# A gate matmul of a recurrent step in four tiles of 32 array columns

## What was changed

One fp32 matmul of each step, that of h's chunk 1 into gate chunk 0, is replaced by four matmuls. Each uses 32 of its 128 weight columns, stands in 32 columns of the array, and writes 32 rows of the bank. The operands and the order of the work around it stay.

```diff
+                def gate_h_tiles(m, k):
+
+                    for j in range(NQ):
+                        rows = slice(j * P // NQ, (j + 1) * P // NQ)
+                        pe.matmul(pre_gate[n % 2][m][rows, s * B:(s + 1) * B],
+                                  wT[:, k, m * P + j * P // NQ:m * P + (j + 1) * P // NQ],
+                                  h_all[:, before, k, last, :], start=False, stop=False, skip_group_check=True,
+                                  tile_position=(0, j * P // NQ))
+
...
                 pe.wait_ge(h_made, 2 * t)
-                gate_h(0, wT[:, 1, :], h_all[:, before, 1, last, :])
+                gate_h_tiles(0, 1)
                 pe.wait_ge(lo_made, 2 * (t - 1) + 1)
```

## The program it belongs to

```python
def step(h, z_t):                                   # h: 32 x 256
    gate = jax.nn.sigmoid(h @ Wh.T + z_t @ Wz.T + b)
    h_new = jnp.tanh(h * leak + gate * z_t)
    return (h_new, h_new)
```

## Baseline

| | |
|---|---|
| time, median of 3 runs | 421.49 us (421.45 to 421.73) |
| the profiled execution: its own time, and its span | 421.7 us, 420.0 us |
| busy: PE, DVE, ACT | 98%, 87%, 69% of the span |
| granted TensorE clock | full in all 40 slices |
| mean of one MATMUL: fp16 h product, fp32 h product (two records each) | 178 ns, 284 ns |
| mean of one leak term (L770), one gate tanh (L634) | 253 ns, 182 ns |
| from 100 to 380 us, L634 waited for DVE L770 | 18.1 us in 67 waits |
| from 100 to 380 us, L634 waited for PE L457 | 7.5 us in 36 waits |

### Its profile

How to read it: one execution, slowest core, us unless ns; L and a number is a source line. 1 busy time by engine, 2 the same in 40 slices (tenths; PEclk the granted TensorE clock), 3 DMA queues, 4 the chain that set the end, 5 groups by cost and what they waited for, 6 DMA issues and landing times.

```text
span 420.0 us, 13718 instructions
## 1 busy us (share of the span) xinstructions
PE 410.7 (98%) x4838; PEld 301.5 (72%) x4838; DVE 365.1 (87%) x1834; ACT 289.8 (69%) x1796; POOL 27.9 (7%) x39
## 2 busy tenths in 40 slices
PE   6989999999999999999999999999999999999997
PEld 3446877777786868777776868687777868686664
DVE  3445889999999999999999999999999999999886
ACT  2123587777777777777777777777777777777554
POOL 2000001010100001010100001010101000010000
PEclk9999999999999999999999999999999999999999
DMA  7980127342443636352423436362424345160301
GB/s 265 423 349 2 52 68 174 99 83 61 106 73 102 102 102 101 103 91 68 103 48 117 88 102 102 101 103 98 75 57 116 64 108 96 52 102 2 48 5 51
DMA packets 11451, 42.67 MB, mean 102 GB/s; under 512 B 1491, under 2 KB 2166, under 8 KB 10358
## 3 DMA queue, kind: packets, MB, share of 16 engines
q0 software_dynamic: 4176, 15.21, 22.6%
q1 hardware_dynamic: 7200, 26.58, 18.2%
q10 hardware_dynamic: 6, 0.00, 0.0%
HBM read 18.19 MB, written 23.59 MB: 99 GB/s over the span
## 4 chain that ended last, share of the span: by engine, by line
PE 82%; DVE 7%; DMA 4%; ACT 3%; SPq 2%; issue 1%; DVEq 0%; ACTq 0%
PE pre_gate L457 26%; PE mlp L303 25%; PE mlp L341 14%; PE pre_gate L303 12%; DMA w<-in_W 4%; PE mlp L278 4%; DVE pre L779 3%; DVE h_lo L788 2%; ACT pre L634 1%; DVE pre L770 1%; SPq L195 1%; ACT h_hi L642 1%; ACT z_hi L613 0%; PE pre_gate L341 0%; ACT h_all L643 0%
## 5 line engine op out<-in xcount | busy, mean ns | idle before, releaser
L779 DVE TENSOR_TENSOR_SCAN pre<-zp,pre 128x64 f32<-128x64 f32 x512 | 121.3, 283 | 25.9 <-ACT pre L634 4.1
L457 PEld LDWEIGHTS pre_gate<-h_hi,wh_part 128*128 128x128 f16 x1530 | 78.5, 96 | 77.3 <-ACT h_hi L642 72.7
L457 PE MATMUL pre_gate<-h_hi,wh_part 128*128 128x32 f16 x1530 | 117.7, 178 | 1.0 <-ACT h_hi L642 1.0
L634 ACT ACTIVATE pre<-pre_gate 128x32 f32<-128x32 f32 x512 | 85.7, 182 | 47.7 <-DVE pre L770 33.4
L770 DVE SCALAR_TENSOR_TENSOR pre<-h_all,leak_col,zp 128x32 f32<-128x32 f32 x510 | 106.1, 253 | 0.0
L457 PE MATMUL pre_gate<-h_all,wT 128*128 128x32 f32 x510 | 102.7, 284 | 0.0
L788 DVE TENSOR_TENSOR h_lo<-h_all,h_hi 128x32 f16<-128x32 f32 x510 | 80.5, 186 | 2.8 <-ACT h_all L643 2.8
L642 ACT ACTIVATE h_hi<-pre 128x32 f16<-128x32 f32 x256 | 50.5, 197 | 46.7 <-DVE pre L779 46.6
L457 PEld LDWEIGHTS pre_gate<-h_all,wT 128*128 128x128 f32 x510 | 75.9, 188 | 0.3
L643 ACT ACTIVATE h_all<-pre 128x32 f32<-128x32 f32 x512 | 72.3, 195 | 0.0
L457 PE MATMUL pre_gate<-h_lo,wh_part 128*128 128x32 f16 x765 | 71.7, 178 | 0.0
(11 more groups left out here) (125 smaller groups left out, 483.1 us busy)
## 6 DMA issues: line engine op xcount, KB each, us to landing
xT<-in_x SPq DMA_DIRECT2D x16, 512.0 KB, 4.1
w<-in_W SPq DMA_DIRECT2D x8, 1024.0 KB, 15.2
out<-h_all POOLq DMA_DIRECT2D x15, 512.0 KB, 5.5
out<-z_hi SPq DMA_DIRECT2D x14, 512.0 KB, 4.9
out<-z_lo POOLq DMA_DIRECT2D x14, 512.0 KB, 5.3
wT<-in_Wt SPq DMA_DIRECT2D x1, 512.0 KB, 11.0
out<-yT SPq DMA_DIRECT2D x1, 512.0 KB, 2.9
down<-in_down SPq DMA_DIRECT2D x1, 256.0 KB, 2.8
```

The source lines that it names most:

```text
L457: return pe.matmul(pre_gate[n % 2][m][:, s * B:(s + 1) * B], weights[:, m * P:(m + 1) * P], h, start=False, stop=stop, skip_group_check=True)
L634: act.activation(gl[c][:, :, 0], pre_gate[n % 2][c][:, s * B:(s + 1) * B], ACT.Tanh, scale=gate_scale).then_inc(gate_out, 1)
L779: dve.tensor_tensor_scan(pre[c].rearrange("p b j -> p (b j)"), zp[:, n % 2, c, s, :, :].rearrange("p b j -> p (b j)"), gl[c].rearrange("p ...
```

## Expected

The prediction took the recurrent step, about 1.44 us and 255 times in a row, as the bound; 0.34 us in place of 0.25 gave 0.09 us per step, 23 us on 421.5, so 444 us, between 430 and 460.

## Timing with the edit

The edit cost 2.1% of the run time.

The changed kernel takes 430.52 us (median of 4 runs, 430.48 to 430.6) beside 421.54 us for the kernel before: ratio 1.0213, 95% interval 1.0195 to 1.023. That is 9.0 us more, or 0.035 us in each of the 255 steps that use h. The spans of the profiled executions are 428.8 and 420.0 us, both at full granted clock.

A forecast was written before the change was run, and what follows sets the result against it.

The forecast's parts named there:

- The changes of width cost time, and tiles side by side don't make up for it: Around chunk 0's tiles: 0.11 us for the change in, 0.15 out, with 0.08 us from first to last tile start.
- The tiles take 0.34 us in place of a slot of 0.25 us, so 0.09 us more per step: In gate chunk 0's products: 0.11 + 0.08 + 0.15 = 0.34 us replace the fp32 matmul's 0.25; 0.09 us taken per step.
- Nearly all of it lies on the path to the tanh, 255 times; side work only fills TensorE's gaps: In each recurrent step, the extra 0.09 us delays the gate tanh almost fully: 255 x 0.09 = 23 us.
- The leak term holds the tanh, so a shorter TensorE path gains nothing: At chunk 0's gate tanh: last matmul ends near 215.59, leak term near 215.60, so a shorter TensorE path shows almost not.
- The strongest way to the other side: At the tiles: free width changes, under 0.25 us, leak term holding the tanh; 420 to 421.5 us, chance of same 0.07.

## Afterwards

### Why the prediction was right in its direction and wrong in its size

Forecast were 444 us, 22.5 us more than before; measured were 430.52 us, 9.0 us more. The main cause of the 9.0 us is that two changes of array width per step make the products with h occupy TensorE for 0.52 us in place of 0.49 us (in some steps by 0.06 to 0.07 us), and behind them stands 0.95 us of side work in most steps. The step is what both take together: 1.44 us became 1.47 us. Where the side work was cut by about 0.2 us in eight steps of a block, with the tiles kept, those steps fell back from 1.465 to 1.473 us to 1.436 to 1.439 us, and the kernel took 427.01 us in place of 430.52.

- *The changes of width cost time, and tiles side by side don't make up for it.* Right. With one full-width matmul moved between the tiles, so two more changes per step and the same instructions, the kernel took 497.2 us. Each change shows as 0.10 to 0.14 us from start to start. The Trainium skill's page TensorEngine Tiling (Array Packing), under Key Properties, says "Changing tiling mode (not just tile) drains the TensorE"; by those gaps the trace agrees.
- *The tiles take 0.34 us in place of a slot of 0.25 us, so 0.09 us more per step.* This is the step that made the number wrong: a step of the kernel grew by 0.035 us on the mean, and 255 x 0.035 is 9 us. The tiles with both changes took 0.30 us: 0.10 into the tiles, 0.06 among them, 0.14 out. And the 0.25 us were read from one step; in another step of the same trace the slot was 0.28 us. In most steps it was no time of the fp32 matmul but ended with a wait: the matmul behind it started 0.67 us after the high part's activation, 0.11 us after VectorE's low part of h, wherever the products of the step had started. The tiles took up part of that wait, so the slot grew by only 0.02 to 0.06 us.
- *Nearly all of it lies on the path to the tanh, 255 times; side work only fills TensorE's gaps.* This failed too, though it moved the number little, as most steps turned out full. The side work didn't fill gaps, it filled TensorE: before the change h's first matmul of a step already started right behind it, 0.31 us after the start of the activation that it needs; with side work cut it comes after 0.25 us, and then the tiles end in time. The longer sequence costs only in steps that are full. The eighth step of a block, with less side work behind it (0.90 us), took 1.437 us before and 1.435 us after, and the last block's steps took 1.43 to 1.44 us in both kernels. Making the low-part matmul in tiles too, which releases the tanh earlier, gave 429.85 us: the path was shorter, but the products with h still occupied TensorE for 0.51 us.
- *The leak term holds the tanh, so a shorter TensorE path gains nothing.* Right in its outcome, not in its reason. With the fp32 matmul left out altogether the kernel took 423.6 us, not less than before. But the tanh then waited for TensorE, 28.7 us in 120 waits from 100 to 380 us, and not for the leak term: the low part of h waits for VectorE, and TensorE stood still for 0.22 us in the matmul's place.
- *The strongest way to the other side*, by the forecast, was that the changes of width cost nothing with few columns in flight. They cost 0.10 and 0.14 us with 32 columns.

### What to carry to other kernels

Before pricing a longer sequence as latency, go through the engine's whole period: the step's own work from first start to first start of the side work, and the side work to the next step. Where the next step starts right behind the side work though its input is there earlier (here after 0.31 us in place of 0.25), the engine's order can bind, and a cost shows only in the steps that are full. Before taking a slot from a trace as an instruction's price, see what the instruction behind it waits for, and read several steps. Tiles amid full-width matmuls pay two changes of width, so keep tiled work together, and don't expect a gain from shortening what had been filling a wait.

### What the runs showed of the hardware that was not expected

In two more kernels the side work was cut by more, and in every step but the first of a block. TensorE's granted clock fell to its lower level, 1.2 GHz, for long stretches: 0.50 from 150 to 280 us with the full-width matmul, with steps of 1.67 us and more, and that kernel took 495.17 us though it computed less than the kernel before. Before the first fall TensorE was busy for 4.36 of 5 us from 75 to 80 us and for 4.37 from 80 to 85 us, at clock 1.00 and with no idle stretch longer than 0.21 us; from 85 to 90 us the clock was 0.56. In a later stretch of it at full clock, from 359 to 372 us, TensorE was busy for 11.28 of 13 us, while in the kernel before it is never idle from 150 to 280 us. With the same cut and the tiles the clock was 0.99 from 150 to 280 us though TensorE was busy for only 115.84 of 130 us, and the mean over the profile 0.948 beside 0.674. Why the tiles held it better isn't shown by any run here. The smaller cut, in eight steps of a block, kept it full.
